# Three kinds of work change engine in a fused windowed-attention, MLP and attention kernel

## The chip, the cores and the metric

One core of a Trainium2 chip runs the whole kernel. The metric is the device time of one execution in microseconds: before, 8928.1 us as the median of 3 runs (8922.54 to 8929.63). Engines: PE is TensorE, DVE is VectorE, ACT is ScalarE, POOL is GpSimd, SP is SyncE, which here issues all transfers.

## The reference

Sixteen images of 64 channels and 56x56 positions (3136 tokens) pass two layers; all arithmetic is in float32.

```python
def layer0(x):                      # windows of 7x7 = 49 tokens, 8 heads of 8 channels
    h = window_cosine_attention(x)  # q, k = x @ qkv_w.T + qkv_b, each divided by its norm,
                                    # softmax(q k^T * scale + bias), times v, projection
    h = relu(group_norm(x + h))
    m = group_norm(h)
    m = relu(m @ w1.T + b1) @ w2.T + b2      # 64 -> 256 -> 64
    return relu(group_norm(h + m))

def layer1(x):                      # 4 heads of 16 channels, over all 3136 tokens
    q, k, v = split(w_qkv @ x)
    attn = softmax(q^T k * 16 ** -0.5)       # 3136 x 3136 for every head and image
    return w_proj @ (attn v) + x
```

## The kernel before

**The second layer is the bulk.** It is done head by head, and for each head in two halves of the queries: 8 stages an image. A stage walks over 25 tiles of 128 keys. For each tile PE computes four score blocks (128 keys x 392 queries, "score", L1251), ACT exponentiates each into a ring of 8 (L829), and PE adds the four into the weighted sums of the values ("weigh", L1263), which gather in one PSUM bank over the stage. Three PSUM banks take turns for the scores. When a stage's last tile is weighed, its sums are copied from the bank to SBUF ("copy", `copy_half`, L1051) and SP stores them ("store"); the first weigh of the next stage waits for that copy.

**The shift.** The softmax needs each query's maximum. A pass of its own computes the scores of queries against keys, 128 x 784 at a time ("max", L1110), and DVE reduces each block (L891). After the last of a stage, `shift_pieces` negates the maximum (L1034) and splits it into three bfloat16 pieces by five small operations in a chain (L1037, L1038, L1039, L1040, L1042). PE transposes the pieces into a row ("shift", L1119), DVE copies the row out (L901), and SP sends it with three transfers to three spare rows of the stacked queries. The first score of the stage waits for these. So the maxima of a stage are found while the stage before it is running.

**The first layer of the next image** runs in between. Its queries and keys ("qk") come from PE (L1125); their bias is added from PSUM to SBUF (L908, four blocks of 128 x 784), POOL squares them (L712), PE sums the squares per head ("sum", L1134), and norms, window scores, softmax, projection, group norms and MLP follow. The second layer's queries and keys are kept as three bfloat16 pieces, stacked along the contraction, for all of this.

**What sets the order.** Nothing is scheduled at run time: each engine has one fixed list of steps an image, executed in order, with semaphores between engines. PE's list is a string of letters (`IMAGE_ORDER` for the 15 images of the loop, `LAST_ORDER` for the last one; s is a score, M a max, W a weigh, H a shift). `follow` (L241) plays these letters against a table of durations (`PARTS`) and places each other engine's steps in the order in which they come up. All first-layer blocks, maxima and shifts share two slots of PSUM banks in turn: PE must wait until the block two before is emptied. A program is thus: setup and the first image's first layer, a loop of 15, the last image, and a tail that finishes its output.

Of the kernel before, what the change touches and what calls it, by code (L numbers as in the profile page):

```python
# [60 lines left out]
SHIFT_PIECES = 1400  # L61
# [21 lines left out]
def at(kind, i=0, j=0, k=0):  # L83
    return Step(kind, i, j, k)
# [106 lines left out]
def maxima_needs(maxima, stages):  # L191
    needs = {at("max", *m): [] for m in maxima}
    for n, stage in enumerate(stages):
        needs[at("shift", stage)] = [(at("max", *STAGE_MAXIMA[stage][-1]), None)]
        if n:
            needs[at("shift", stage)].append((at("shift", stages[n - 1]), None))
        first = at("max", *STAGE_MAXIMA[stage][0])
        if stage in (0, 6) and first in needs:
            needs[first].append((at("stack", stage // 2 if stage == 0 else 3), None))
    return needs  # L200
# [11 lines left out]
    "MssMsMsssMWssMsMssWMssMssMWMsssMsMssWMMssWsssMsMssWMsMssWMsssMsMWMsssMsMWMsssMsqqqqsssMWMsMMsssWuMMWMMsssHMsssWs"  # L212
    "WssppssMWssMMsssMWMssMsssMssMWMsvskkWssspsssWMsWsssMstWMsssMstkksssWWoMMsssMsssWMstWsMsstkkssssWoMMssWssMsstvsss"
    "MWMsstkksssWWMssMsssMWosssMMsWsMssstMssWsMktWsssMksssWssMWMsssossMWMsssMsWMssstMWsssMMssWsMssMssWMssMsWssMMsWsss"
    "psssMWHssMssMWMsssjksWsssMWMssstssMWMsssMWMsskvWjsssMssostMssWMMWssMssMsstkksssWWsMsMsssMWMsssMMsssMWMsssWMsssMW"
    "ssMsosssMtssMWMMWsMsstMssWMkkssWsssvWsssMssossMMsWttssMWoMsMsssMMsWMsjsjsssMsWMMsWgssMsMssWssWsgssMHsssMMsssWWMM"
    "sssMsssMWMsssMssMWWMsssFMssWsMssMssMWgsssMMssWgsMssMWMsssMssMWssMMsWsMMsMssMssMWMWMsssMMsssMWsMssaassMsMWMMsssMW"
    "MsssMWMsssMWMsssMMWsMsMsMsssMWMsssbssWsMsMWMsssaassWHMsssaasWsMMsWsssMMsWsssMbsMssWMsssMWMsssMsMsWMsMsssWsMMsssW"
    "sMssMsWMsssMWMssMssMsssMWMsMssWMssMWMsssaassMWMsssMWMssMssWMsssMWMssbbsssMWssMsMWsssgMsssMWMMsssMsWsssWsMssMWMss"
    "MsssMWgssHsMssMWssMMsWMsssMMssWssMMsssWMsszzssWMsssMWMMsssMsWsMssMsWMssMsWssMssMWsssMMssWMsssMWssMsMssWssMMsssWM"  # L220
    "ssMWsMssMWsMMsssMWssMMssWMsssMMsssMWsMssMWsMssMWMssMssssWsssMsMWsMssMsWMsssMWMssMssMWMsssMsszzsssWWMyHsssMMssWMs"
    "ssMWsssMMssWssMsMsWMsssMWssMMsssWMsssMWsMssMWMssMsssMssMWMssMWsMssMssMWMsssMWsssMMssWMsssMWsssMMssWssMMsssWssMWs"
    "ssMWssMMsssWssMMssWsMssMWMsssMssMssMWMWMssyysMsssMWssMMssWMsssFHssWsMMsssWssMMsssWMMsssWMMsssWssMMsssWMsssMWsssM"
    "MssWsMssMsWMsssMWsssMMssWsMssMsWMssMsWssMMssWsMssMWssMMsssWssMsMsWsMssMssWsssWssMsMssWsssMWssMMsssWssMHssWssMsWs"
    "ssMMssWsMssMssWMMsssWssMMsssWssMsMWW")
LAST_ORDER = (
    "MMsssMsssMWMssMssMWMssMssMssWsMMssWsssMMssWsMssMsWMssMWssMssMssMWMsssMWMsssMsMssWMMsssWMssMssWsMssWsMsssMWMsssMW"
    "MsssMsMWHssMMsssWMMsssMWssMsMsWMsssMssMssMWssMMsWssMssMWMsssMWMsssMMsssMWMssMWsssMMssWMsssMWsMssMWsMsssMsMssWMsM"
    "ssWssMMssWMsssMWsssMMssWMsssMWsssMMssWssMssWsssMWsHssMMsssWMssMsWMsssMWssMMsssWMsssMWssMMsssWMsssMWsMsMssWsssMMs"
    "sWsMssMsWMsssMWssMMsssWMsssMWssMMssWsssMMssWssMMsssWsMsMssWMssMsWMssMsWssMMsssWMssMWssMssMssMsWMssMssWWssMssMssM"  # L230
    "sWMssMWMsssFMsssWMssMsWsssMMssWMsssMWHsssMMssWsMssMWssMsMssWMssWsssMMssWsssMMssWsMssWsMMssWsssMMsssWMsssMWsMsMss"
    "WsssMMssWMsssMWsssMMssWsssMMsWsssMMsWsssMMsWsssMWsssMMssWssMsWsMMssWsssFsssMWMsssMWsssMMssWssMWsssHMssMsWssMWssM"
    "MsssWssMMssWsssMMsWsssMsMsWMsssMWssMMsssWssMMsssWMssWssMMsssWssMMsssWsMWssMMsssWssMMssWssMsMsWsMssMWsssMMssWsMss"
    "sMWssMMsssWssMMssWssMsMsWMsssWssMssWsssHMsMssWMssMsWMssMWsssMMssWssMsMsWsMssMsWssMMsssWMssMWsMsssMWsssMMssWssMsM"
    "ssWMsssMWsssMMssWMsssMWsssMMssWsMsssMWMsssMWssMsMssWMssMWsssMMssWsssMMssWsssMMssWsMWssMMsssWssMMsssWMsssMsWsssWs"
    "MssMsWHssMMsssWMsssMWssMsMssWMsssMWssMMsssWMsssMWsssMMssWssMMsWsMssMWsssMMssWsssMMssWsssWssMMsssWMsssMWssMMsssWM"
    "ssMsWssMMsssWssMMsssWMssMsWssMMsssWssMMsWssWssMMsssWssMMsssWMssMssWsssWsssHssWsssWsssssWsssWsssssWssssWsssWsssss"
    "WsssWsssssWsssWsssssWsssWsssssWsssWssssWsssssWsssWsssssWsssWsssssWsssWsssssWsssWsssssWsssWsssssWsssWsssssWW")


def follow(needs, letters, slot=0):  # L241
# [16 lines left out]
    for _ in tasks:  # L258
# [25 lines left out]
        else:  # L284
            offered[e].remove(n)
            duration += SHIFT_PIECES * (kind == "max" and step[1:] == STAGE_MAXIMA[step.i][-1])
# [32 lines left out]
def attention_mlp_kernel(nc, x, qkv0, qkv0_b, logit_scale, table, rel_index, proj0, proj0_b, gn1_w, gn1_b,  # L319
# [10 lines left out]
    with ctx:  # L330
# [3 lines left out]
        def sem(name):  # L334
# [92 lines left out]
        s_max_filled, s_max_taken, s_max_pieces, s_shift_rows, s_shift_copied, s_shift_loaded = (sem(n) for n in (  # L427
            "max_filled", "max_taken", "max_pieces", "shift_rows", "shift_copied", "shift_loaded"))
# [8 lines left out]
        s_dve_chain, s_shift_chain = sem("dve_chain"), sem("dve_shift_chain")  # L437
# [243 lines left out]
        def _(pl):  # L681
# [19 lines left out]
            def step(it, b):  # L701
# [23 lines left out]
                elif it.kind == "wsum":  # L725
# [4 lines left out]
                                            .broadcast_to([128, 16, WTOK]), ALU.mult).then_inc(s_win_probs, 1)  # L730
                elif it.kind == "piece_l":
# [9 lines left out]
                elif it.kind == "vcopy":  # L741
# [7 lines left out]
                    nc.gpsimd.tensor_copy(v_all[:, h, :, 0:D1], v_staged[:, 0:TILES, h, :]).then_inc(s_v_copied, 1)  # L749

# [12 lines left out]
        def _(act):  # L763
# [7 lines left out]
            def step(it, b):  # L771
# [53 lines left out]
            def weight_exp(u, b):  # L825
                act.wait_ge(s_scores, b * UNITS + u + 1)
                if u >= EXP_RING and u % 4 == 0:
                    act.wait_ge(s_pv_done, b * QUADS + u // 4 - 1)
                nc.scalar.activation(exps(u), PS[:, u % SCORE_BANKS, 0:GTOK], ACT.Exp,  # L829
                                     scale=D1 ** -0.5).then_inc(s_exps, 1)  # L830

# [10 lines left out]
        def _(dve):  # L842
# [26 lines left out]
            def step(it, b):  # L869
# [17 lines left out]
                if it.kind == "max":  # L887
# [5 lines left out]
                    if (stage, tile, pair_) == STAGE_MAXIMA[stage][-1]:  # L893
                        dve.wait_ge(s_max_taken, max_count(it, b))
                        shift_pieces(stage, b + 1 if stage == 0 else b)
# [7 lines left out]
                elif it.kind == "qk":  # L903
                    if it.i == 0 and not isinstance(t, int):
                        for h in range(H1):
                            dve.wait_ge(s_stacks[h], t * 192)
                    dve.wait_ge(s_qk_product, t * 4 + it.i + 1)
                    nc.vector.tensor_scalar(both_sides(tok_qk, it.i), slot(), bqk0, None, ALU.add)\  # L908
                      .then_inc(s_qk_biased, 1)
# [7 lines left out]
                elif it.kind == "copy":  # L917
                    copy_half(it.i, b)
# [103 lines left out]

            def shift_pieces(stage, image):

                m = [0]
                t0, t1 = STAGE_TILES[stage % 2]
                nt = t1 - t0

                def part(ins):
                    m[0] += 1  # L1030
# [306 lines left out]
```

## Time and profile before

| | |
|---|---|
| median of 3 runs | 8928.1 us |
| profiled execution, its own time | 8930.8 us |
| its span, first to last instruction | 8928.7 us |
| PE busy | 8444.4 us (95%) |
| DVE busy | 7493.6 us (84%) |
| ACT busy | 6326.0 us (71%) |
| POOL busy | 835.1 us (9%) |
| mean granted clock of PE | 0.98 |

Busy time is the union of an engine's recorded instructions. For PE the recorded ends are modelled and neighbouring matmuls overlap, so a busy PE may still be waiting between them. The chain goes back from the last instruction, at each step to what released it, and so tells on which engine's work the end depended. Where a line number is given, it is that of the kernel before; the changed kernel's numbers are up to 40 higher.

### The profile page before, as it was taken

The numbers are of one execution on the slowest core, as the hardware profiler recorded it, in microseconds if no ns is written. First come the engines' busy times: TensorE is split into PE (matmuls) and PEld (weight loads), VectorE is DVE, ScalarE is ACT, GpSimd is POOL, SyncE is SP. The second block draws the span as 40 slices with busy tenths as digits, with TensorE's granted clock in tenths as the row PEclk, the third lists the DMA queues.
The fourth block names the chain that finished last, engine by engine and source line by source line (L and its number), as shares of the span: only waits on it lengthen the run. The fifth ranks groups of instructions, "written<-read, shape, count | busy, mean of one in ns | idle before, by whom it ended". The sixth has DMA issues, their size and how long they took to land.

```text
span 8928.7 us, 373040 instructions
## 1 busy us (share of the span) xinstructions
PE 8444.4 (95%) x145926; PEld 4093.4 (46%) x145926; DVE 7493.6 (84%) x9622; ACT 6326.0 (71%) x13874; POOL 835.1 (9%) x676
## 2 busy tenths in 40 slices
PE   4799999999999999999999999999999999999997
PEld 2344444444444444444444444444444444444443
DVE  3788888888888888888888888888888888888885
ACT  1377677776767777677776777767777776777776
POOL 3110101001010010101101010010100101010000
PEclk8799999999999999999999999999999999999998
DMA  1201102020110201102011110201102011020110
GB/s 32 40 14 27 27 20 37 12 38 18 28 28 15 41 15 27 27 13 42 14 26 27 23 34 12 42 17 25 28 15 40 15 27 27 13 43 13 29 23 19
DMA packets 123209, 226.00 MB, mean 25 GB/s; under 512 B 57218, under 2 KB 89090, under 8 KB 121354
## 3 DMA queue, kind: packets, MB, share of 16 engines
q1 hardware_dynamic: 121490, 201.52, 12.4%
q8 instruction: 1269, 20.79, 1.0%
q14 instruction: 450, 3.69, 0.1%
HBM read 67.50 MB, written 42.73 MB: 12 GB/s over the span
## 4 chain that ended last, share of the span: by engine, by line
PE 76%; DVE 12%; issue 5%; SPq 3%; DMA 3%; ACT 1%; DVEq 0%; POOL 0%; POOLq 0%; ACTq 0%
PE PS L1251 22%; PE PS L1110 21%; PE PS L1263 20%; DVE small L891 7%; PE PS L1151 3%; PE PS L1171 3%; DVE small L930 2%; PE PS L1203 1%; DMA tok_unit<-in_query_ident 1%; PE PS L1141 1%; PE PS L1212 1%; SPq L619 1%; PE PS L1160 1%; PE PS L1182 1%; DVE win_scores L933 1%
## 5 line engine op out<-in xcount | busy, mean ns | idle before, releaser
L829 ACT ACTIVATE exps<-PS 128x392 f32<-128x392 f32 x12800 | 5502.0, 500 | 2087.5 <-PE PS L1251 1659.7
L891 DVE TENSOR_REDUCE small<-PS 128x1 f32<-128x784 f32 x6400 | 5878.1, 966 | 698.8 <-PE PS L1110 662.2
L1110 PE MATMUL PS<-k_stack,q_stack 96*32 96x392 bf16 x51200 | 3250.9, 334 | 225.5 <-DVE small L891 85.1
L1251 PE MATMUL PS<-q_stack,k_stack 99*32 99x392 bf16 x51200 | 3397.4, 333 | 26.9 <-ACT exps L829 12.6
L1263 PE MATMUL PS<-exps,v_all 128*32 128x392 f32 x25600 | 2687.4, 495 | 1.2 <-issue 1.0
L1251 PEld LDWEIGHTS PS<-q_stack,k_stack 99*32 99x32 bf16 x51200 | 1349.1, 95 | 1782.3 <-ACT exps L829 1033.2
L1110 PEld LDWEIGHTS PS<-k_stack,q_stack 96*32 96x32 bf16 x51200 | 1193.6, 96 | 1774.9 <-DVE small L891 967.6
L1263 PEld LDWEIGHTS PS<-exps,v_all 128*32 128x32 f32 x25600 | 749.6, 110 | 333.4 <-ACT exps L829 48.5
L729 POOL TENSOR_TENSOR win_scores<-win_scores,small 128x784 f32<-128x784 f32 x256 | 384.2, 1502 | 1860.0 <-DVE small L942 1860.0
L930 DVE TENSOR_REDUCE small<-PS 128x16 f32<-128x784 f32 x256 | 247.5, 967 | 182.6 <-PE PS L1151 181.2
L1151 PE MATMUL PS<-kmask,tok_unit 113*64 113x392 f32 (+1 forms) x2048 | 375.4, 502 | 16.5 <-DMA tok_unit<-in_query_ident 15.7
L781 ACT ACTIVATE win_probs_t<-PS 98x1024 f32<-98x1024 f32 x256 | 260.4, 1023 | 129.0 <-PE PS L1171 126.9
L776 ACT ACTIVATE win_scores<-win_scores 128x784 f32<-128x784 f32 x256 | 220.3, 861 | 140.1 <-DVE win_scores L933 139.0
L1171 PE MATMUL PS<-ident_f,win_scores 128*98 128x128 f32 x2048 | 283.4, 285 | 25.4 <-POOL win_scores L729 25.2
L933 DVE TENSOR_TENSOR win_scores<-PS,small 128x784 f32<-128x784 f32 x256 | 249.4, 974 | 31.6
L1171 PEld LDWEIGHTS PS<-ident_f,win_scores 128*98 128x98 f32 x2048 | 222.5, 131 | 99.5 <-DVE small L891 42.5
L941 DVE TENSOR_REDUCE small<-win_scores 128x16 f32<-128x784 f32 x256 | 244.7, 956 | 0.0
L1151 PEld LDWEIGHTS PS<-kmask,tok_unit 113*64 113x64 f32 (+1 forms) x2048 | 132.8, 134 | 195.6 <-issue 117.8
L715 POOL TENSOR_TENSOR small<-small,vec 128x1 f32<-128x1 f32 x48 | 26.4, 549 | 2029.0 <-DVE small L976 2029.0
L734 POOL TENSOR_TENSOR piece_l<-tok_h,tok_qk 128x784 bf16<-128x784 f32 x64 | 106.7, 1678 | 932.3 <-ACT tok_qk L823 932.3
L749 POOL COPY v_all<-v_staged 128x400 f32<-128x400 f32 x64 | 31.3, 519 | 1730.1 <-DVE o_st L1051 947.1
L1182 PEld LDWEIGHTS PS<-win_probs_t,win_v 98*32 98x32 f32 x8192 | 103.2, 110 | 60.2 <-issue 32.7
(113 smaller groups left out, 3044.9 us busy)
## 6 DMA issues: line engine op xcount, KB each, us to landing
q_stack<-tok_qk SPq DMA_DIRECT2D x320, 98.0 KB, 3.7
k_stack<-tok_qk SPq DMA_DIRECT2D x320, 98.0 KB, 4.2
kmask<-tok_unit SPq DMA_DIRECT2D x1024, 12.2 KB
att<-scratch_att SPq DMA_DIRECT2D x68, 196.0 KB
z_half<-scratch_z SPq DMA_DIRECT2D x34, 392.0 KB, 6.3
inv_sums<-scratch_rden SPq DMA_DIRECT2D x272, 49.0 KB, 2.1
scratch_att<-o_st SPq DMA_DIRECT2D x512, 26.0 KB
out<-inv_sums SPq DMA_DIRECT2D x68, 196.0 KB, 2.7
```

Of the source, the lines that this page charges most:

```text
L729: nc.gpsimd.tensor_tensor(S3, S3, rden[:, 16 * half:16 * half + 16].unsqueeze(2) .broadcast_to([128, 16, WTOK]), ALU.mult).then_inc(s_win_ ...
L781: nc.scalar.activation(win_probs_t[0:2 * WTOK, 2 * half:2 * half + 2, :], PS[0:2 * WTOK, it.bank:it.bank + 2, :], ACT.Copy)\
L829: nc.scalar.activation(exps(u), PS[:, u % SCORE_BANKS, 0:GTOK], ACT.Exp, scale=D1 ** -0.5).then_inc(s_exps, 1)
L891: nc.vector.tensor_reduce(max_parts[:, n_:n_ + 1], slot(), op=ALU.max, axis=AX.XY)\
L930: link(nc.vector.tensor_reduce(top, scores, op=ALU.max, axis=AX.X, negate=True))
L933: nc.vector.tensor_tensor(pair(win_scores, half).rearrange("p (a h m) -> p a h m", a=2, m=WTOK), scores, top.unsqueeze(3).broadcast_to([12 ...
L941: link(nc.vector.reduce_sum(den[:, sl], S3, axis=AX.X))
L1110: last = mm(PS[32 * r:32 * r + 32, it.bank + j, 0:GTOK], q_stack[0:STACK, stage // 2, q0:q0 + 32], k_stack[0:STACK, stage // 2, chunk * GT ...
L1151: last = mm(PS[64 * (w % 2):64 * (w % 2) + m, it.bank + i // 2, 0:GTOK], tok_unit[0:CH + WTOK, q0:q0 + m], kmask[0:CH + WTOK, :, w * WTOK: ...
L1171: last = nc.tensor.transpose(PS[0:2 * WTOK, it.bank + p, q * 128:(q + 1) * 128], win_scores[:, c0:c0 + 2 * WTOK], ident_f32[:])
L1251: last = mm(PS[32 * r:32 * r + 32, u % SCORE_BANKS, 0:GTOK], k_stack[0:STACK + SHIFT, h, k0:k0 + 32], q_stack[0:STACK + SHIFT, h, c * GTOK ...
L1263: last = mm(PS[32 * j:32 * j + 32, PV_BANK, 0:GTOK], v_all[:, stage // 2, kt, :], exps(4 * quad + j), start=(kt == 0), stop=(kt == TILES - 1))
```

## The change

Three kinds of work change engine. The bias of queries and keys goes from DVE (`tensor_scalar`) to ACT (an Identity activation with a bias). The copy of the weighted sums goes from DVE to ACT. Of the shift's small operations the negated maximum stays on DVE; the split into pieces becomes a step of its own on POOL ("pieces"), in four operations where there were five: the last piece is written by the subtraction itself. PE's letters are new throughout; the letter counts, and so PE's instructions, are the same. The durations in the table that `follow` uses are changed for the moved parts.

```diff
-    "max": (("PE", 334), ("DVE", 884)), "shift": (("PE", 160), ("DVE", 220), ("SP", 2260)),
-    "copy": (("DVE", 560),), "store": (("SP", 1240),),
+    "max": (("PE", 334), ("DVE", 884)), "pieces": (("POOL", 1500),), "shift": (("PE", 160), ("DVE", 220), ("SP", 2260)),
+    "copy": (("ACT", 400),), "store": (("SP", 1240),),
-    "qk": (("PE", 660), ("DVE", 1040), ("POOL", 1450)), "sum": (("PE", 1320), ("DVE", 570)),
+    "qk": (("PE", 660), ("ACT", 720), ("POOL", 1450)), "sum": (("PE", 1320), ("DVE", 570)),
-        needs[at("shift", stage)] = [(at("max", *STAGE_MAXIMA[stage][-1]), None)]
+        needs[at("pieces", stage)] = [(at("max", *STAGE_MAXIMA[stage][-1]), None)]
+        needs[at("shift", stage)] = [(at("pieces", stage), None)]
 IMAGE_ORDER = (
-    "MssMsMsssMWssMsMssWMssMssMWMsssMsMssWMMssWsssMsMssWMsMssWMsssMsMWMsssMsMWMsssMsqqqqsssMWMsMMsssWuMMWMMsssHMsssWs"
+    "sMMssssMsMMsssWsMMWssMssMWMssMssMsWssMMsWssMsMsssWsMWssMsssMMMMsssWMsssMqqqsMssWMqWMMssMsssuvMsWMWssssssWsHMppsM"
...
@@ POOL
+            def shift_pieces(stage, count):
...
+                wait_apart(pl, s_max_negated, count)
+                nc.gpsimd.tensor_copy(high, value).then_inc(s_shift_chain, 1)
+                pl.wait_ge(s_shift_chain, (count - 1) * 3 + 1)
+                nc.gpsimd.tensor_tensor(rest, value, high, ALU.subtract).then_inc(s_shift_chain, 1)
+                wait_apart(pl, s_shift_chain, (count - 1) * 3 + 2)
+                nc.gpsimd.tensor_copy(middle, rest).then_inc(s_shift_chain, 1)
+                pl.wait_ge(s_shift_chain, (count - 1) * 3 + 3)
+                nc.gpsimd.tensor_tensor(low, rest, middle, ALU.subtract).then_inc(s_max_pieces, 1)
@@ ACT
+                elif it.kind == "qk":
...
+                    act.wait_ge(s_qk_product, t * 4 + it.i + 1)
+                    nc.scalar.activation(both_sides(tok_qk, it.i), PS[:, it.bank:it.bank + 2, 0:GTOK], ACT.Identity,
+                                         bias=bqk0).then_inc(s_qk_biased, 1)
...
+            def copy_half(stage, b):
+
+                act.wait_ge(s_pv_done, (b * STAGES + stage + 1) * TILES)
...
+                nc.scalar.activation(o_st[:, stage % 2, :], PS[:, PV_BANK, 0:GTOK], ACT.Copy).then_inc(s_out_copied, 1)
```

Where it shows in the engines' lists (rows marked ISA are waits):

DVE, first image period of the loop, from the last maximum of stage 1 on. Before:

```order
L894 ISA
L1034 TENSOR_REDUCE small<-small 128x12
L1032 ISA
L1037 CAST neg_pieces<-small 128x12
L1032 ISA
L1038 TENSOR_TENSOR small<-small,neg_pieces 128x12
L1032 ISA
L1039 CAST neg_pieces<-small 128x12
L1032 ISA
L1040 TENSOR_TENSOR small<-small,neg_pieces 128x12
L1032 ISA
L1042 CAST neg_pieces<-small 128x12
```

Now, from the negation (L932) on; L927 is a maximum, L948 the norms' reciprocal, L940 the copy of the transposed row:

```order
L930 ISA
L932 TENSOR_REDUCE small<-small 128x12
L926 ISA
L927 TENSOR_REDUCE small<-PS 128x1
L947 REGISTER_ALU
L948 RECIPROCAL tok_h<-tok_h 128x392
L937 ISA
L939 ISA
L940 COPY neg_rows<-PS 36x128
```

The five piece operations between the negation and the next work are gone.

POOL, after the fourth square of the same image: the scaling of the finished sums, a doubling of the values' input, then the windows' normalised probabilities (L729). Before:

```order
L740 TENSOR_TENSOR att<-att,inv_sums 128x784
L720 ISA
L499 ISA
L723 COPY x_tw<-x_w 128x784
L728 ISA
L729 TENSOR_TENSOR win_scores<-win_scores,small 128x784
```

Now (numbers of the new file: L743 scaling, L724 doubling, L761 to L767 the pieces):

```order
L743 TENSOR_TENSOR att<-att,inv_sums 128x784
L721 ISA
L500 ISA
L724 COPY x_tw<-x_w 128x784
L500 ISA
L761 CAST neg_pieces<-small 128x12
L762 ISA
L763 TENSOR_TENSOR small<-small,neg_pieces 128x12
L500 ISA
L765 CAST neg_pieces<-small 128x12
L766 ISA
L767 TENSOR_TENSOR neg_pieces<-small,neg_pieces 128x12
```

The pieces of stage 1 stand behind the scaling and the doubling, each with its own wait ahead of it.

ACT, at the end of stage 0, from the exponential of the stage's last but one tile block on. Before, exponentials and the copy of transposed probabilities (L781) only:

```order
L826 ISA
L829 ACTIVATE exps<-PS 128x392
L826 ISA
L828 ISA
L829 ACTIVATE exps<-PS 128x392
L780 ISA
L781 ACTIVATE win_probs_t<-PS 98x1024
```

Now, from the stage's last exponential on:

```order
L856 ACTIVATE exps<-PS 128x392
L853 ISA
L855 ISA
L856 ACTIVATE exps<-PS 128x392
L861 ISA
L863 ISA
L866 ACTIVATE o_st<-PS 128x392
L853 ISA
L856 ACTIVATE exps<-PS 128x392
```

One exponential of the next stage goes first, then the copy with its two waits, and the further exponentials stand behind it.

## Rows read from the trace of the kernel before

**Rows 1.** The page: busy time (1), shares of the chain (4).

```profile
PE 8444.4 (95%) x145926; PEld 4093.4 (46%) x145926; DVE 7493.6 (84%) x9622; ACT 6326.0 (71%) x13874; POOL 835.1 (9%) x676
PE 76%; DVE 12%; issue 5%; SPq 3%; DMA 3%; ACT 1%; DVEq 0%; POOL 0%; POOLq 0%; ACTq 0%
```

**Rows 2.** Line L916: duration min/median/max, first and last start; its second start.

```profile
L916 DVE RECIPROCAL tok_h<-tok_h x16: 2580/2583/2603, 107.4 to 7977.6; 128x392 f32<-128x392 f32 x16
...
408.85 2.58 DVE L916 RECIPROCAL tok_h<-tok_h 128x392 f32<-128x392 f32 x1
```

**Rows 3.** Windows: one period, and the last image with the end.

```profile
2028.97:2569.50 540.53, 522.25 (x9117) 254.26 (x9117) 466.69 (x600) 394.24 (x866) 49.25 (x41) 0.99 0.13 25
8470.00:8929.00 459.00, 404.00 (x7447) 187.87 (x7435) 321.61 (x399) 337.64 (x800) 7.92 (x5) 0.94 0.09 22
```

**Rows 4.** Windows of 20 us in one image.

```profile
2010.00:2030.00 20.00, 16.99 (x241) 6.90 (x242) 19.53 (x26) 10.93 (x22) 9.51 (x8) 1.00 0.24 54
2270.00:2290.00 20.00, 20.00 (x317) 8.91 (x313) 13.88 (x20) 15.32 (x33) 0.00 (x0) 1.00 0.01 3
```

**Rows 5.** The chain in the first of them: start us, us, what.

```profile
...
2014.40 1.05 DVE tok_qk L908
...
2022.46 1.64 DVE neg_pieces L1037
```

**Rows 6.** Groups by line, shapes together: what leaves DVE, and L891 (busy us, mean ns, idle before).

```profile
L891 DVE TENSOR_REDUCE small<-PS 128x1 f32<-128x784 f32 x6400 | 5878.1, 966 | 698.8 <-PE PS L1110 662.2
L908 DVE TENSOR_SCALAR tok_qk<-PS,vec 128x784 f32<-128x784 f32 x64 | 63.7, 1030 | 20.0 <-PE PS L1125 18.4 <-DMA k_stack<-tok_qk 0.5
L1051 DVE COPY o_st<-PS 128x392 f32<-128x392 f32 x128 | 71.5, 558 | 62.0 <-PE PS L1263 62.0
L1037 DVE CAST neg_pieces<-small 128x13 bf16<-128x13 f32 (+1 forms) x128 | 31.4, 245 | 4.4
L1038 DVE TENSOR_TENSOR small<-small,neg_pieces 128x13 f32<-128x13 f32 (+1 forms) x128 | 38.4, 300 | 4.4
L1039 DVE CAST neg_pieces<-small 128x13 bf16<-128x13 f32 (+1 forms) x128 | 22.2, 174 | 4.4
```

**Rows 7.** DVE and POOL in order of time: start us, us, instruction.

```profile
2022.46 1.62 DVE L1037 CAST neg_pieces<-small 128x12 bf16<-128x12 f32 x1
...
2127.49 0.18 DVE L1037 CAST neg_pieces<-small 128x13 bf16<-128x13 f32 x1
2127.70 0.17 DVE L1038 TENSOR_TENSOR small<-small,neg_pieces 128x13 f32<-128x13 f32 x1
...
2016.37 5.84 POOL L712 TENSOR_TENSOR tok_h<-tok_qk 128x784 f32<-128x784 f32 x4
2022.17 1.88 POOL L740 TENSOR_TENSOR att<-att,inv_sums 128x784 f32<-128x784 f32 x1
```

**Rows 8.** Groups by line and shape: ACT's nearest operations.

```profile
L799 ACT ACTIVATE win_scores<-PS,vec 128x784 f32<-128x784 f32 x64 | 55.5, 922 | 6.4 <-PE PS L1203 4.3
L786 ACT ACTIVATE tok_qk<-PS 128x392 f32<-128x392 f32 x128 | 63.6, 497 | 36.7 <-PE PS L1182 36.1
```

**Rows 9.** Waits: us in total, times, longest.

```profile
DVE o_st L1051 <- PE PS L1263: 62.0, 47, 40.7
```

**Rows 10.** POOL's nearest operations: one line's spread, then groups.

```profile
L712 POOL TENSOR_TENSOR tok_h<-tok_qk x64: 1489/1492/1496, 93.2 to 7969.5; 128x784 f32<-128x784 f32 x64
...
L715 POOL TENSOR_TENSOR small<-small,vec 128x1 f32<-128x1 f32 x48 | 26.4, 549 | 2029.0 <-DVE small L976 2029.0
L723 POOL COPY x_tw<-x_w 128x784 f32<-128x784 f32 x64 | 53.6, 837 | 413.4 <-PE PS L1160 411.4
L708 POOL COPY x_w<-x_in 128x392 f32<-128x392 f32 x64 | 34.0, 540 | 583.8 <-DMA x_in<-in_x 583.4
```

**Rows 11.** The chain where PE runs freely: start us, us, what.

```profile
...
2000.33 0.33 PE PS L1251 x8
2000.67 0.66 PE PS L1263 x8
```

More of the change, by code:

```diff
@@ L217 @@
[L217 to L221, printed above, removed]
@@ L285, in follow @@
             offered[e].remove(n)
-            duration += SHIFT_PIECES * (kind == "max" and step[1:] == STAGE_MAXIMA[step.i][-1])
+            duration += NEGATE * (kind == "max" and step[1:] == STAGE_MAXIMA[step.i][-1])
         free[e] = begin + duration
@@ L426, in attention_mlp_kernel @@
         s_stacks = [sem(f"stacks_loaded{h}") for h in range(H1)]
[L427 to L428 removed]
+        s_max_filled, s_max_taken, s_max_negated, s_max_pieces, s_shift_rows, s_shift_copied, s_shift_loaded = (sem(n) for n in (
+            "max_filled", "max_taken", "max_negated", "max_pieces", "shift_rows", "shift_copied", "shift_loaded"))
         s_scores, s_exps, s_pv_done, s_out_copied, s_out_stored = (sem(n) for n in (
@@ L730, in step @@
                                             .broadcast_to([128, 16, WTOK]), ALU.mult).then_inc(s_win_probs, 1)
+                elif it.kind == "pieces":
+                    shift_pieces(it.i, shift_count(it, b))
                 elif it.kind == "piece_l":
@@ L749, in step @@
                     nc.gpsimd.tensor_copy(v_all[:, h, :, 0:D1], v_staged[:, 0:TILES, h, :]).then_inc(s_v_copied, 1)
+            def shift_pieces(stage, count):
+                t0, t1 = STAGE_TILES[stage % 2]
+                nt = t1 - t0
+                high, middle, low = (neg_pieces[:, pc * nt:(pc + 1) * nt] for pc in range(3))
+                value, rest = neg_max[:, t0:t1], neg_rest[:, t0:t1]
+                wait_apart(pl, s_max_negated, count)
[6 more added lines that the diff above has]
+                nc.gpsimd.tensor_tensor(low, rest, middle, ALU.subtract).then_inc(s_max_pieces, 1)
             for it in PROLOGUE["POOL"]:
@@ L817, in step @@
                     weight_exp(it.i, b)
+                elif it.kind == "qk":
+                    if it.i == 0 and not isinstance(t, int):
+                        for h in range(H1):
+                            act.wait_ge(s_stacks[h], t * 192)
+                    act.wait_ge(s_qk_product, t * 4 + it.i + 1)
+                    nc.scalar.activation(both_sides(tok_qk, it.i), PS[:, it.bank:it.bank + 2, 0:GTOK], ACT.Identity,
+                                         bias=bqk0).then_inc(s_qk_biased, 1)
+                elif it.kind == "copy":
+                    copy_half(it.i, b)
                 elif it.kind == "norms":
@@ L830, in weight_exp @@
                                      scale=D1 ** -0.5).then_inc(s_exps, 1)
+            def copy_half(stage, b):
+                act.wait_ge(s_pv_done, (b * STAGES + stage + 1) * TILES)
+                if stage == 0:
+                    act.wait_ge(s_out_stored, b * 512 + STORED)
+                else:
+                    act.wait_ge(s_out_stored, (b * STAGES + stage - 1) * 64 + STORED)
+                nc.scalar.activation(o_st[:, stage % 2, :], PS[:, PV_BANK, 0:GTOK], ACT.Copy).then_inc(s_out_copied, 1)
             for it in PROLOGUE["ACT"]:
@@ L894, in step @@
                         dve.wait_ge(s_max_taken, max_count(it, b))
-                        shift_pieces(stage, b + 1 if stage == 0 else b)
+                        t0, t1 = STAGE_TILES[stage % 2]
+                        nc.vector.tensor_reduce(neg_max[:, t0:t1], max_parts[:, t0 * PAIRS:t1 * PAIRS]
+                                                .rearrange("p (t q) -> p t q", q=PAIRS), op=ALU.max, axis=AX.X,
+                                                negate=True).then_inc(s_max_negated, 1)
                 elif it.kind == "shift":
@@ L902, in step @@
                                           PS[0:3 * (t1 - t0), it.bank, 0:64].bitcast(bf16)).then_inc(s_shift_copied, 1)
[L903 to L909, printed above, removed]
                 elif it.kind == "sum":
```

75 lines of the change are left out of this document (27 added, 48 removed).

## The prediction

> **What bounds the kernel now.** I read the page first: TensorE (PE) is busy 95% of the span, VectorE (DVE) 84%, ScalarE (ACT) 71%, GpSimd (POOL) 9%. The reader should not stop at 95%: the chain that ended last runs through PE for only 76% of the span and through DVE for 12% [rows 1]. PE is recorded as busy in much time in which it really waits, as for a bank that DVE has yet to empty.
>
> Then the windows. L916 runs once an image; from its second start (408.85) to its last (7977.6) are 14 periods, so one image takes 540.6 us [rows 2]. In one such period PE is busy 522.3, DVE 466.7, ACT 394.2, POOL 49.3; in the last 459 us, the last image and the end, DVE is at 321.6, 70% [rows 3]. So it is the 15 images of the loop where this change can earn.
>
> Inside the period DVE's load is uneven. Of two windows of 20 us, in the first, where the biases of queries and keys and one set of shift pieces run, DVE is busy 19.5 and PE only 17.0; in the other PE is busy 20.0 and DVE 13.9 [rows 4]. The chain in the first runs through a bias (L908, 1.05) and through a piece (L1037, 1.64) [rows 5]. Work taken off DVE in such a place shortens the path; where PE is full it does not.
>
> **The change, part by part, for one image.**
>
> Removed from DVE. Four biases at 1.030 us: 4.1. Eight copies of the weighted sums at 0.558: 4.5. Eight sets of five piece operations (the negated maximum stays): L1037 takes 0.245, L1038 0.300, L1039 0.174 and the other two as much, so 1.07 a set and 8.5 in all [rows 6]. In a set they start every 0.21 us [rows 7], 0.035 more than they last, so five gaps add 0.17 a set, 1.4 in all. Sum: 18.5 us of DVE's 466.7.
>
> How much of that reaches the end? From below: DVE is busy 84% of the span and on the chain for 12%, one part in seven [rows 1]; a seventh of 18.5 is 2.6. From above: all 18.5. The visible idle of PE in a period is 540.5-522.3 = 18.3 [rows 3]. I take two thirds, 12.4, nearer the top, because the biases (4.1) and one set of pieces (1.62 and four more at 0.21: 2.5) lie in the stretch where DVE is full [rows 4, 7], and because DVE works through a queue of maxima of 0.966 each [rows 6]: time taken away anywhere in a backlog is found again at the maximum that PE waits for. What is late next is PE itself.
>
> One page to weigh here. By its busy time PE could give back at most the 18.3, less what the turn of the loop costs. The Trainium skill, "Trainium Kernel Development and Optimization" (Performance Expectations), says that matmul busy time is a bad measure of the distance to the limit because matmuls are pipelined. By that rule the slack is larger than 18.3 and the whole 18.5 could come back; the trace agrees in so far as 95% busy stands beside 76% on the chain.
>
> Added to ACT. A bias there reads 128x784 from PSUM with a bias column like L799: 0.92; a copy has L786's shape: 0.497 [rows 8]. That is 4x0.92 + 8x0.497 = 7.7 us on an engine that has 540.5-394.2 = 146 us idle in the period [rows 3]. Behind each copy stand the exponentials of the next stage, and PE may run only three score banks ahead; the copy waits for the last weighing of its stage. DVE's copy waited 62.0 us over 47 times, one of them the 40.7 at the end: some 0.46 each [rows 9]. Wait and copy are 0.96 a stage, 7.7 an image; with the biases 11.4 at most if none were hidden. Below nothing by 1.0 at most, since the two operations are 0.11 and 0.06 shorter than on DVE (4x0.11 + 8x0.06). I take 0: ACT's idle, over a quarter of the period, covers it; without that cover it is the 11.4.
>
> Added to POOL. Four small operations a stage, each waiting for the one before. Nothing like them is in the trace on POOL. Nearest rows: copies of 392 and 784 columns take 0.540 and 0.837, so 0.76 ns a column and 0.24 without columns; the one-column power of L715 takes 0.549 [rows 10]. From below DVE's 0.174, from above 0.549: 0.7 to 2.2 a set. I take 0.3 with the wait, 1.2 a set, near the copies. POOL's own time does not matter (49 of 540). What matters is when the set ends: PE stands at the transposition until then, and all its later matmuls behind it. In the new order PE does, from the last maximum of a stage to the transposition, 8 scores, 3 weighings and 1 maximum in stage 1; the other seven stages have 11 scores or more. Two scores take 0.33 and a weighing 0.66 [rows 11], a maximum has as many matmuls as two scores: stage 1 has 3.6 us of cover. Needed after PE's last maximum: DVE's 0.97 for it and some 0.2 for the negation, then 1.2 on POOL, 2.4; plus one or two maxima of DVE's backlog. So stage 1 may stall about 1 us, the rest nothing: 1 us an image; bounds 0 and 16 (2 at each of eight stages). POOL's queue adds to this in stage 1: the pieces now stand behind the four squares, the scaling (which waits for the spread of the inverse sums) and a doubling (which waits for PE's values). In the trace the scaling started as the last square ended, 2022.2 [rows 7], so its transfer had landed; then 1.88, 0.84 and 1.2 put the end of the pieces 3.9 us behind the last square [rows 7, 10], while PE, released by the same square, has the sum, the values and the 3.6 to do.
>
> A second page to weigh. L1037 took 1.62 where 0.18 is usual, and ended just as POOL's scaling did (2024.08 against 2024.05) [rows 7]. The Trainium skill, "SBUF — State Buffer" (SBUF: two separate sides), says that DVE operations of certain kinds and a GpSimd operation hold a shared port pair exclusively for a whole instruction, and the trace agrees in that place. By that rule POOL's pieces may now wait behind a DVE operation instead: in stage 1 DVE's reciprocal (L916, 2.58 [rows 2]) comes just after, and if it counted, PE would lose some 1 us an image more, 15 in all, and the sum would be 8772. By the rows POOL never lost: L712 lies between 1.489 and 1.496 in all its 64 runs [rows 10]. I keep the rows' answer.
>
> PE's new order issues the same instructions; what it does to changes of shape and stops I cost at nothing either way, its gain being inside the two thirds. Outside the loop DVE has 30% idle, so nothing is gained there, and ACT's two last copies add 1 us at most: 0.
>
> Sum: -12.4 + 1.0 = -11.4 an image, times 15 = -171 us. The profiled execution took 8930.8 (span 8928.7 and 2.1 around it), 2.7 above the median of the three runs, 8928.1. 8930.8 - 171 = 8760; against the median 8757.
>
> **Rivals.**
>
> All of it: DVE's 18.5 comes back whole, with no new stall. 15 x 18.5 = 278: 8650. For it: the backlog of maxima, the full stretch. Against: windows where PE is full already.
>
> Little of it: PE's own work is the limit, and only the seventh that lay on the chain comes back. 15 x 2.6 = 39: 8889. For it: PE busy 95%. Against: 12% of the chain on DVE, whose work still falls by 4%.
>
> ACT in the way: copies and biases stand in front of exponentials that PE needs, 11.4 an image falls on PE and cancels the gain: 8928, no change. For it: three score banks only. Against: 146 us of idle.
>
> Slower: the shift comes too late. POOL's four operations cost like L715, 2.2 a set, and often stand behind a product of 1.5 (L712's kind), 3.7 after the negation; PE stops at the transposition. At 2 us in each of eight stages 16 an image, 240 in all, against 186 gained (15 x 12.4): 8928 + 54 = 8982. It decides from 12.4/8 = 1.55 us a stage. For it: one in-order queue now joins the pieces to transfers and to DVE's sums. Against: seven stages have more cover than stage 1.
>
> That the change does not do what it says can be excluded: the moved operations stand on their new engines in the order.
>
> **How the numbers follow.** Forecast 50% (own range 8680 to 8850), all of it 13%, little of it 12%, ACT in the way 10%, late shift 15%. A measurement of this kernel tells about 0.2%, 18 us, from no change. Faster by more: 50 + 13 + 12 and a tenth of the ACT case, 76%; within: the rest of that case, 9%; slower: 15%. The range for 8 in 10 leaves out a tenth or less at each side: 8640 to 8955.
>
> **What would show it.** Right: a period between L916's starts of about 529; DVE near 448 in it, ACT near 402; DVE's share of the chain clearly under 12%; POOL's pieces at 0.25 to 0.35 each; waits of PE before the transposition under 1 us. Wrong: pieces of over 0.5 us or long waits before the transposition (late shift); ACT idle before the copies that shows as PE waiting for exponentials (ACT in the way); PE well over 80% of the chain and a period of over 535 (little of it).

## The result: slower

| | median us | runs | ratio to before, 95% interval |
|---|---|---|---|
| before | 8925.3 | 4 (8920.9 to 8929.6) | |
| changed | 9008.2 | 4 (8993.5 to 9013.8) | 1.0087 [1.0074, 1.0100] |

The change costs 83 us where 171 less were forecast. The page of the changed kernel, busy time and chain, answers to [rows 1]:

```profile
PE 8508.5 (94%) x145926; PEld 4041.7 (45%) x145926; DVE 7264.9 (81%) x8790; ACT 6431.7 (71%) x14066; POOL 940.6 (10%) x1188
PE 79%; DVE 8%; issue 5%; SPq 3%; ACT 2%; DMA 2%; POOL 1%; DVEq 0%; ACTq 0%; POOLq 0%
```

DVE has shed 229 us of work and a third of its share of the chain, and the end came later all the same. The norms' reciprocal, now L948, marks the images as in [rows 2]; below it one period, the columns as in [rows 3] (length, then the busy time of PE, PEld, DVE, ACT and POOL, the granted clock, the share and rate of the transfers).

```profile
405.31 2.59 DVE L948 RECIPROCAL tok_h<-tok_h 128x392 f32<-128x392 f32 x1
L948 DVE RECIPROCAL tok_h<-tok_h x16: 2591/2593/2602, 106.2 to 8052.6; 128x392 f32<-128x392 f32 x16
2043.31:2590.30 546.99, 526.64 (x9118) 251.14 (x9118) 453.13 (x550) 401.78 (x881) 55.82 (x74) 0.99 0.14 25
```

From 405.31 to 8052.6 are 14 periods of 546.2 us, against 540.6: 5.6 an image, 84 in 15. The whole loss is in the loop. DVE is down by 13.6 in a period (466.69 to 453.13; 18.5 were to leave it), ACT up by 7.5 (394.24 to 401.78, forecast 7.7). PE's visible idle time is 20.4 where it was 18.3, so most of the loss stands inside its recorded busy time.

The moved work is as cheap as forecast. Groups of ACT and POOL (busy us, mean ns, idle before), answering to [rows 6, 8 and 10], and one set of pieces in order of time:

```profile
L866 ACT ACTIVATE o_st<-PS 128x392 f32<-128x392 f32 x128 | 63.6, 497 | 35.9 <-PE PS L1263 34.2
L841 ACT ACTIVATE tok_qk<-PS,vec 128x784 f32<-128x784 f32 x64 | 58.5, 915 | 67.6 <-PE PS L1125 66.0
L763 POOL TENSOR_TENSOR small<-small,neg_pieces 128x13 f32<-128x13 f32 (+1 forms) x128 | 26.9, 210 | 10.5 <-POOL neg_pieces L761 0.3
```

```profile
2042.65 0.20 POOL L761 CAST neg_pieces<-small 128x12 bf16<-128x12 f32 x1 [1.45 <-DVE small L932]
2042.93 0.21 POOL L763 TENSOR_TENSOR small<-small,neg_pieces 128x12 f32<-128x12 f32 x1
2043.27 0.20 POOL L765 CAST neg_pieces<-small 128x12 bf16<-128x12 f32 x1
2043.55 0.21 POOL L767 TENSOR_TENSOR neg_pieces<-small,neg_pieces 128x12 bf16<-128x12 f32 x1
```

Four operations of 0.2, done 1.1 us after they start. The last of them ran beside the reciprocal (2043.31 to 2045.90) in 0.21 us, and no piece operation took over 0.218 in the whole run: the case that the prediction priced at 15 us, POOL behind DVE, did not happen. So neither "ACT in the way" nor the late shift can be read here by price. What did grow is a wait. These rows are waits of the loading of weights (PEld; us in all, times, longest), which stands for PE's place in its stream. Before:

```profile
PEld PS L1251 <- ACT exps L829: 1033.2, 3779, 0.7
PEld PS L1110 <- DVE small L891: 967.6, 2964, 6.2
```

Changed:

```profile
PEld PS L1251 <- ACT exps L856: 1157.2, 4017, 1.0
PEld PS L1110 <- DVE small L927: 910.6, 2597, 2.9
```

Scores wait 124 us longer for exponentials, maxima only 57 less for DVE. At the transposition PE waited 0.6 us at most (`PE PS L1119 <- DVE small L927: 9.0, 15, 0.6`), so the shift is not late in the new order either. And DVE's freed time has become idle time: the group of the maxima (last columns: idle before, what ended it), to be held against L891 in [rows 6], where DVE waited 662.2 for PE; and the same as a wait, with its count and the longest.

```profile
L927 DVE TENSOR_REDUCE small<-PS 128x1 f32<-128x784 f32 x6400 | 5906.8, 968 | 1084.7 <-PE PS L1110 1044.5
```

```profile
DVE small L927 <- PE PS L1110: 1044.5, 1334, 12.0
```

### The profile page after: what moved, and what is told of

The parts are those of the page before. It is cut to its first block, busy times and chain, and to the rows that moved or that the text cites. A ratio compares the mean times of both kernels' runs of the same rounds, so it can differ in the third digit from the quotient of the medians.

```text
span 9008.3 us, 373032 instructions
## 1 busy us (share of the span) xinstructions
PE 8508.5 (94%) x145926; PEld 4041.7 (45%) x145926; DVE 7264.9 (81%) x8790; ACT 6431.7 (71%) x14066; POOL 940.6 (10%) x1188
## 3 DMA queue, kind: packets, MB, share of 16 engines
q8 instruction: 1269, 20.79, 1.0%
## 4 chain that ended last, share of the span: by engine, by line
PE 79%; DVE 8%; issue 5%; SPq 3%; ACT 2%; DMA 2%; POOL 1%; DVEq 0%; ACTq 0%; POOLq 0%
PE PS L1251 22%; PE PS L1110 21%; PE PS L1263 21%; DVE small L927 6%; PE PS L1151 4%; PE PS L1171 3%; SPq L620 2%; PE PS L1182 1%; PE PS L1160 1%; PE PS L1141 1%; PE PS L1212 1%; ACT exps L856 1%; PE PS L1203 1%; DMA scratch_att<-o_st 1%; DVE small L960 1%
## 5 line engine op out<-in xcount | busy, mean ns | idle before, releaser
L927 DVE TENSOR_REDUCE small<-PS 128x1 f32<-128x784 f32 x6400 | 5906.8, 968 | 1084.7 <-PE PS L1110 1044.5
L1110 PE MATMUL PS<-k_stack,q_stack 96*32 96x392 bf16 x51200 | 3216.2, 335 | 133.1 <-DVE small L927 95.2
L1263 PE MATMUL PS<-exps,v_all 128*32 128x392 f32 x25600 | 2687.5, 495 | 5.3 <-ACT exps L856 3.6
L1251 PEld LDWEIGHTS PS<-q_stack,k_stack 99*32 99x32 bf16 x51200 | 1330.8, 95 | 1952.1 <-ACT exps L856 1157.2
L1110 PEld LDWEIGHTS PS<-k_stack,q_stack 96*32 96x32 bf16 x51200 | 1160.6, 96 | 1706.5 <-DVE small L927 910.6
L1263 PEld LDWEIGHTS PS<-exps,v_all 128*32 128x32 f32 x25600 | 744.5, 110 | 337.6 <-ACT exps L856 84.7
L761 POOL CAST neg_pieces<-small 128x13 bf16<-128x13 f32 (+1 forms) x128 | 25.1, 196 | 2604.2 <-DVE small L932 2604.2
L1182 PE MATMUL PS<-win_probs_t,win_v 98*32 98x49 f32 x8192 | 123.3, 208 | 40.1 <-issue 29.8
```

The source lines that it names most:

```text
L927: nc.vector.tensor_reduce(max_parts[:, n_:n_ + 1], slot(), op=ALU.max, axis=AX.XY)\
L1110: last = mm(PS[32 * r:32 * r + 32, it.bank + j, 0:GTOK], q_stack[0:STACK, stage // 2, q0:q0 + 32], k_stack[0:STACK, stage // 2, chunk * GT ...
L1251: last = mm(PS[32 * r:32 * r + 32, u % SCORE_BANKS, 0:GTOK], k_stack[0:STACK + SHIFT, h, k0:k0 + 32], q_stack[0:STACK + SHIFT, h, c * GTOK ...
L1263: last = mm(PS[32 * j:32 * j + 32, PV_BANK, 0:GTOK], v_all[:, stage // 2, kt, :], exps(4 * quad + j), start=(kt == 0), stop=(kt == TILES - 1))
```

## The experiments

All were timed in rounds beside the kernel before. Differences are between the medians of the kernel and of the kernel before in the same call; a ratio whose interval holds 1 is no difference. The change is two things, moved work and a new order of PE's letters, so the first four take these apart.

**E1 and E2: the moves without the new order, the new order without the moves.** E1 is the changed kernel with the three old order strings; E2 the kernel before with the three new ones.

```diff
E1: the changed kernel with
- PROLOGUE_ORDER, IMAGE_ORDER, LAST_ORDER of the changed kernel
+ PROLOGUE_ORDER, IMAGE_ORDER, LAST_ORDER of the kernel before
E2: the kernel before with the same lines, - and + exchanged
```

> All three moves of the changed kernel, with TensorE's letters of the kernel before (8925). Theory 'order' (the moves free VectorE as forecast, the new letters lose more than that): 8700 to 8880 us, TensorE's stalls at maxima well under the changed kernel's. Theory 'engines' (the copies and biases on ScalarE hold up the exponentials, the letters do not matter): 8990 to 9030 us, like the changed kernel, with scores stalled.

> The kernel before with the changed kernel's letters for TensorE and nothing moved. Theory 'order': 9030 to 9150 us, slower than the changed kernel (9008), because the letters lose and VectorE is not relieved. Theory 'engines': about 8925 us, as before.

E1: 8954.1, ratio 1.0038 [1.0025, 1.0052], 31 above. E2: 9137.4, 1.0242 [1.0228, 1.0256], 214 above. The new order loses with the moves (54 more than E1) and far more without them, for which it was not made. But the moves by themselves lose too, and that neither theory had. The two also show what the moves are worth in the new order: from 214 above to 83, 131 us.

**E3 and E4: one move each, old order.** E3 has only the pieces on POOL, E4 only the copies on ACT.

> The kernel before with its letters, only the shift pieces moved to GpSimd (10 us of VectorE an image). Theory 'order': 8800 to 8900 us. Theory 'engines': at or under 8925 too, since ScalarE is not touched; it does not tell the two apart but gives the part's own worth. If the transposition came late it would be over 8940.

> The kernel before with its letters, only the copies of the weighted sums moved to ScalarE. Theory 'order': 8870 to 8925 us (4.5 us of VectorE an image, two thirds of it back, times 15, is 45). Theory 'engines': 8950 to 9010 us, the exponentials behind each copy come late.

E3: 8911.3, 0.9986 [0.9977, 0.9995], 12 below. E4: 8961.1, 1.0048 [1.0032, 1.0063], 38 above. E3 misses the range of the theory "order" and E4 lies in that of "engines": the copies are the loss. Since PE runs its old list in E4, its trace can be laid over the one of before. The longest new stop of PE is at a maximum in stage 3, about 1.35 us an image. DVE, then POOL there in E4:

```profile
2239.00 1.45 DVE L990 TENSOR_TENSOR small<-small,vec 128x1 f32<-128x1 f32 x1
2240.80 2.74 DVE L902 TENSOR_REDUCE small<-PS 128x1 f32<-128x784 f32 x3
...
2238.57 1.87 POOL L740 TENSOR_TENSOR att<-att,inv_sums 128x784 f32<-128x784 f32 x1 [3.96 <-DMA inv_sums<-scratch_rden]
```

The same in the kernel before:

```profile
2239.53 0.15 DVE L981 TENSOR_TENSOR small<-small,vec 128x1 f32<-128x1 f32 x1
2240.49 1.86 POOL L740 TENSOR_TENSOR att<-att,inv_sums 128x784 f32<-128x784 f32 x1 [5.36 <-DMA inv_sums<-scratch_rden]
```

The group norm's product of one column, 0.15 us, takes 1.45 and ends with POOL's scaling, as L1037 did in [rows 7]. The rule of the port pair that the prediction quotes from the Trainium skill's "SBUF — State Buffer" (SBUF: two separate sides) covers this too, and the trace agrees with its 1.45 us. Before, the scaling's transfer landed just after the product; in E4 the scaling starts 1.9 us sooner (1.4 against the product), and the maxima behind the product come 1.3 us late. Why the transfer lands sooner was not traced.

**E5 and E6: keep the two apart.** POOL's scaling waits for the group norm; E5 is E4 with this, E6 is E1 with it.

```diff
                     k, f = it.i, finish(it.i, b)
+                    if k == 1 and not isinstance(t, int):
+                        pl.wait_ge(s_gn_affine, t * 3 + 2)
                     pl.wait_ge(s_att_loaded[k], b * 32 + 32)
```

> Copies alone on ACT, in the old order, and POOL's second scaling of the sums waits for the second group norm's affine step on DVE, so that the two can't meet. Theory collision: the copies' loss (38 us over before) comes from that one meeting, 1.35 us at one maximum of each of 15 images and about 0.6 in its wake, 29 us in all; the kernel then stands 0 to 18 us above before. Rival, copies in the way of exponentials: the loss stays, 30 to 45 us above before.

> All three moves in the old order with the same wait on POOL. Theory collision: from 31 us above before it falls by 25 to 32, to between 3 below and 8 above. Rival, the moves themselves cost: 25 to 35 us above before.

E5: 8939.3, 1.0012 [1.0003, 1.0021], 13 above: 26 of the 38 are gone. E6: 8924.0, 0.9997 [0.9988, 1.0006]: 34 are gone and nothing is left of the 31. The theory "collision" holds. Its price is more than the 1.35 us, and the windows show one reason (all columns as in [rows 3], the granted clock third from the end). E4, then E5:

```profile
2235.00:2245.00 10.00, 8.27 (x144) 3.56 (x140) 9.86 (x13) 6.83 (x15) 1.87 (x1) 0.93 0.13 28
2245.00:2255.00 10.00, 9.75 (x152) 4.34 (x148) 7.97 (x9) 6.47 (x15) 0.00 (x0) 0.90 0.01 2
```

```profile
2235.00:2245.00 10.00, 9.33 (x180) 4.05 (x172) 9.93 (x14) 7.66 (x16) 1.89 (x1) 1.00 0.14 33
2245.00:2255.00 10.00, 9.68 (x160) 4.16 (x152) 8.16 (x10) 7.01 (x15) 0.00 (x0) 1.00 0.01 2
```

PE, held up in the first window, is granted 0.93 and 0.90 of its clock in the two, 1.00 without the meeting: (0.07 + 0.10) x 10 = 1.7 us of full speed, so 3.4 us at 1.2 GHz in place of 2.4. That is not so in every image: over the same 40 us of the 14 images of E4's loop the granted clock is 1.00 in seven, 0.96 in six and 0.91 in one, so 0.9 us of full speed on average. The measured price is 26 / 15 = 1.7 an image, less than stall and clock added; how far they lie over one another was not measured.

**E12: only take work off DVE.** In the old order, biases and copies of 8 columns and one copy in place of the five piece operations. That leaves work out (the bias and the sums of most columns, the pieces' split), gives it to nobody, and is the prediction's main term by itself.

> The kernel before in its own order, with work left out on DVE and given to nobody: biases and copies of 8 columns in place of 784 and 392, and one copy in place of the five piece operations. Some 14 to 15 of the 18.5 us that the change took off DVE are gone in each image, with no load on another engine. The prediction's step (two thirds come back): 9.7 us an image, 145 us below before. Rival (the freed time turns into DVE waiting for PE): 5 to 30 us below before.

8909.5, 0.9978 [0.9969, 0.9987], 19 below: 1.3 us an image. The period and the maxima's group:

```profile
2028.00:2566.70 538.70, 520.40 (x9109) 253.89 (x9102) 453.75 (x568) 395.30 (x867) 49.26 (x41) 0.99 0.14 25
L891 DVE TENSOR_REDUCE small<-PS 128x1 f32<-128x784 f32 x6400 | 5881.0, 966 | 796.7 <-PE PS L1109 758.5
```

DVE does 12.9 us less in a period (466.69 to 453.75), a tenth of which comes back; its wait for PE grew from 662.2 to 758.5. The rival holds, in the old order.

**E8: pieces and biases, no copies.** Old order, POOL and ACT as in the change, the copies on DVE.

> Pieces on POOL and biases on ACT, copies left on DVE, old order. Theory, DVE's time is worth little in this order: pieces alone stood 12 us below before and the biases add nothing, 5 to 15 below. Rival, time freed where DVE is full comes back (the prediction's step): the biases give two thirds of 4.1 us in 15 images, 41, so 45 to 55 below.

8913.0, 0.9982 [0.9973, 0.9991], 14 below: the biases add nothing to E3, though they lie where DVE is full [rows 4].

**E7 and E11: two visible stalls of the new order taken away.** Both start from the changed kernel and touch only the loop's letters.

```diff
E7
- ...WssMsssMMMMsssWM...   ...MssMMWMMsssMMMWMsss...
+ ...WssMsMsMsMsMssWM...   ...MsMsMWMsMsMsMMWMsss...
E11 (o: products L1182, j: projection)
- ...WMssMWsosssMkksssW...   ...MsssMWMssossMjsssMWMW...
+ ...WMssMWssssMkksossW...   ...MsssMWMssssMosssMWMjW...
```

> The changed kernel, with scores put between the maxima in two places of the loop's order in stage 0 where three or four maxima stand side by side; all else as changed. Theory bursts: those maxima wait 0.5 to 0.84 us each for a bank, 3.0 us an image, and this is the new order's loss; 35 to 45 us less than the changed kernel, 40 to 50 above before. Rival, the stall only moves to the scores that follow: within 12 us of the changed kernel, 70 to 88 above before.

> The changed kernel with two letters of the loop's order moved: the products of L1182 for windows 3 and 7 run some 50 and 35 instructions later, the projection behind the latter with it. Theory instruction supply: both stalls (1.26 and 0.87 us an image, 32 us in all) go mostly; 20 to 32 us less than the changed kernel, 50 to 62 above before. Rival, the new order is short of work for PE there and the stall moves on to the next wait: within 9 us of the changed kernel.

E7: 8999.2, 72 above before, against 83 unbroken. E11: 9001.6, 73 above. The theories miss; the rivals (the stall moves on) fit, E11 at the edge of its 9 us. The intervals of both (1.0067 to 1.0094) overlap the changed kernel's, so even the 10 us are not clear of noise. E11 rests on this place in the changed kernel, where PE stops inside one run of 64 small products:

```profile
2148.10 0.86 PE L1182 MATMUL PS<-win_probs_t,win_v 98*32 98x49 f32 x60
2150.22 0.28 PE L1182 MATMUL PS<-win_probs_t,win_v 98*32 98x49 f32 x4 [1.26 <-issue]
```

Its waits, changed kernel, then E11:

```profile
PE PS L1182 <- issue: 29.8, 32, 1.5
```

```profile
PE PS L1182 <- issue: 1.2, 1, 1.2
```

29 us of stops are gone and some 10 at most came back.

**E9, E10 and E16: are those stops a matter of places in the program?** They wait for no semaphore. The profile has a queue of instructions (packets, MB, share of 16 engines' span):

```profile
q8 instruction: 1269, 20.79, 1.0%
```

These are packets of 16 KB, each taking 0.010 x 16 x 9008 / 1269 = 1.1 us, and 80 an image for PE's 18,236 matmuls and loads (the period above) and the waits between them, so some 250 instructions in one. The two stops an image in L1182 end 120 to 150 instructions after such a packet starts, and 1.2 to 1.5 us after it has landed. The Trainium skill, "Runtime: NRT & Kernel Launch" (Instruction fetch mechanics), has blocks of 16 KiB, 256 instructions, and calls the cost of crossing one mostly hidden; the trace agrees on the size, and on "mostly" with two such stops to 80 packets an image. These runs put more instructions ahead, in setup: E9 in the kernel before, E10 in the changed one, E16 in E8.

```diff
+            for _ in range(75):      # E10: 120, E16: 11
+                mm(PS[:, 7, 0:1], w_p0c..., bv0, start=True, stop=True)
             mm(PS[:, 7, 0:1], w_p0c..., bv0, start=True, stop=True)
```

> The kernel before, with a one-column product of the setup repeated 75 times at the start of TensorE's program, so that all its later instructions stand 150 places further on; the order and everything else is as before. Theory instruction supply: PE runs dry for 1 to 1.5 us where the 64 small products of L1182 (128 instructions in 0.9 us) fall into the 140 instructions behind the start of a packet of the instruction queue; before has at most one such place, after this shift seven of eight would be, 10 us an image if none is hidden; 60 to 155 us slower than before. Rival, the stalls come from the semaphores of the new order and not from places in the program: within 9 us of before.

> The changed kernel with the same product repeated 120 times, 240 places further on; order and engines as changed. Theory instruction supply: the stalls in L1182 of 1.26 and 0.87 us fall to about 1.0 and 0.8 and two weaker ones go, 0 to 2 us an image, so 5 to 30 us less than the changed kernel, 52 to 77 above before. Rival, no effect of places: within 9 us of the changed kernel.

E9: 8926.5, 1.0004 [0.9995, 1.0013]. E10: 9042.8, 1.0130 [1.0114, 1.0145], 115 above. Both miss the theory, E9 lies where its rival said, and the expectations rested on a wrong size: the traces have two matmuls for each such product, so with their loads the shifts were 300 and 480, which is 44 and 224 more than whole 256s. The first reciprocal came 8 us later in E9 (107.4 to 115.4) and 27 in E10 (106.2 to 133.1). By the periods of the traces (539.69 for 540.63, 546.53 for 546.24) E9's 15 images are 14 us shorter (10 by the medians and the 8) and E10's 4 longer. In E10 the stop in window 3 stands 3 scores further on, as 224 (32 short of 256) would put it. The last run was to tell whether 256 is the period:

> Pieces on POOL and biases on ACT in the old order, and a one-column product of the setup repeated 11 times, which puts PE's later instructions 44 places on. The shift of 300 places in e9 (44 more than 256) took 0.95 us off each image of the loop, 14 us, and cost 16 us at the start for its 75 products. Theory, stops go with places of period 256: 11 products cost about 2 us and the gain is the same 14, on top of the 14 of the two moves: 20 to 30 us below before. Rival, the gain of e9's loop was chance or needs all 300: 8 to 16 us below before.

8902.2, 0.9969 [0.9958, 0.9981], 28 below, as the theory said, and the best of all. (The 16 us at the start that its expectation takes from E9 are not in the trace: it shows 8.) Its interval overlaps E8's a little, but its period too is shorter, 538.82 for 540.01. Places do matter, by some 14 us; they don't explain 83. Nor is it stops in L1182 that went, 3.2 us in all in the kernel before: where the 14 us arise was not found.

**E13 to E15: in which part of an image does the new order lose?** Both orders have used the same letters at letter 820, so halves can be joined; E13 to E15 are E6 (moves, old order, scaling held) with these loops:

```diff
E13: old[:820] + new[820:]
E14: new[:820] + old[820:]
E15: new[:120] + old[119:]  (less its first v, which the new start has had)
```

> All three moves and the wait of POOL's second scaling; the loop's order is the old one up to letter 820 (in stage 4) and the new one behind it, where both have used the same letters. By the stalls counted in the changed kernel the second half holds about 2 us an image of the new order's loss: 15 to 45 us above before. Rival, the loss arises in the first half only: within 10 us of before.

> The other half: the new order up to letter 820 and the old one behind it, else as the run before. By the counted stalls of stages 0 to 3 3.7 us an image and about 1 us of added changes of shape: 40 to 75 us above before. Rival, the loss is spread evenly over the image: 35 to 45 above before here and in the other half alike.

> The new order for the first 120 letters alone (stage 0 up to the first four products behind the spread), the old one for the rest, else as the two runs before. Theory stage 0 (rows of maxima, six scores in a row while PE waits for the shift): 25 to 50 us above before. Rival, the loss comes from the first layer's blocks that are laid out differently in stages 1 to 3: within 12 us of before.

| | above before | ratio |
|---|---|---|
| E13 | 16 | 1.0018 [1.0009, 1.0027] |
| E14 | 65 | 1.0071 [1.0058, 1.0085] |
| E15 | 29 | 1.0031 [1.0019, 1.0043] |

The parts add up: with E6 at -3, the start costs 32, the rest of the first half 36, the second half 19 (each to some 10 us), 87 in all for the 86 between E6 and the changed kernel. The first 120 letters, 8% of the order, hold over a third. The first 50 us of three images, E6, then E15:

```profile
1439.00:1489.00 50.00, 47.09 (x693) 21.61 (x697) 37.73 (x43) 32.91 (x68) 11.40 (x14) 0.91 0.39 79
1978.20:2028.20 50.00, 46.57 (x677) 21.56 (x679) 37.18 (x42) 32.60 (x67) 11.34 (x14) 0.90 0.39 79
2518.90:2568.90 50.00, 44.79 (x677) 21.12 (x681) 37.12 (x43) 32.43 (x67) 11.37 (x14) 0.93 0.40 79
```

```profile
1445.50:1495.50 50.00, 45.45 (x656) 20.39 (x657) 35.46 (x40) 30.87 (x63) 12.36 (x15) 0.90 0.40 79
1987.80:2037.80 50.00, 45.53 (x657) 20.20 (x657) 35.70 (x40) 30.80 (x63) 12.30 (x15) 0.91 0.38 78
2530.60:2580.60 50.00, 45.87 (x654) 20.30 (x655) 34.97 (x39) 30.86 (x63) 12.43 (x15) 0.88 0.39 78
```

In the same time PE does 656 matmuls in place of 682 on average (the letters differ, so this is rough), and DVE and ACT do less as well: none of the three has more to do than in E6. Which waits for which is not shown.

The clock has a part in it. At the turn of the loop PE stops once for over 3 us. Stretches of 30 us around that stop, one image of E6, then one of E15:

```profile
2514.00:2544.00 30.00, 24.54 (x419) 12.22 (x414) 21.53 (x25) 16.82 (x39) 1.10 (x3) 0.89 0.47 95
1982.80:2012.80 30.00, 24.14 (x376) 10.35 (x368) 19.99 (x25) 15.34 (x36) 1.59 (x3) 0.83 0.50 97
```

Of 14 images E6 has 0.89 in ten and 0.83 in four, E15 0.83 in thirteen and 0.77 in one, the changed kernel 0.83 in thirteen: with the new start PE stays at 1.2 GHz longer. On average E15 is granted 0.047 less than E6, which over 30 us is 1.4 us of full speed an image, so at most some 21 of the 32 us. Why the clock stays down was not tested.

## Why the prediction was wrong

**The step that failed** is "two thirds, 12.4", with its reason that "time taken away anywhere in a backlog is found again at the maximum that PE waits for". E12 measured it in the old order: 12.9 us off DVE gave 1.3 back, a tenth. The three moves themselves, kept from colliding (E6), gave 3 us in all where this step had 15 x 12.4 = 186. The backlog does not last: DVE waits for PE before a maximum 1334 times in the changed kernel, and such a wait swallows what was gained before it. The lower bound, a seventh by DVE's share of the chain [rows 1], came nearest there, and even it was high. But it is no rule either: in the new order the same moves were worth 131 us (E2 to the changed kernel), 8.7 an image, though E2's chain too has only 11% on DVE. There weighings had waited for DVE's copy (`PE PS L1263 <- DVE o_st L1051: 50.5, 32, 1.8`), which the old order never did. What relief is worth hangs on the order. The windows [rows 4] misled: a full DVE in 20 us says that it works, not that its work is what PE waits for. E8 took the biases out of that very window for nothing.

**The second step** is PE's new order, costed "at nothing either way". It costs 86 us over the same moves without their collision (E6), the whole result. That the same instructions are issued said nothing: with the same moves scores wait 1157 us for exponentials against 1054 in E6 (`PEld PS L1253 <- ACT exps L858: 1054.4, 3863, 0.8`, the same two lines of code). Nothing in the rows of before could size it; it deserved bounds and a case of its own instead of a place inside the gain.

**ACT at 0** was nearly right by price: the copies without the collision cost 13 us (E5), 0.8 an image of the 7.7 that was the bound. What the sum missed was an effect on other queues: POOL's scaling started 1.9 us sooner, which put it beside a small DVE operation. The prediction weighed that meeting only for the pieces it would remove, not for places where the change could make a new one. It cost 26 to 34 us in the old order. In the changed kernel the same product never took over 0.62 us, so there it is not the cause.

**The pieces** at 0.3 each and 1.2 a set were right: 0.2, and 1.1 a set. They gain 12 us alone, and in the new order PE waits 0.6 us at most at the transposition, so the late shift, the one rival on the slower side, is out: its sign was right for a reason that did not occur. The 12 us match the 1.62 us of L1037 [rows 7], whose wake at the next maximum went from 1.29 to 0.54 in E3, 0.75 x 15 = 11.

**"What would show it"** asked for a DVE share of the chain under 12%, DVE near 448 and ACT near 402. They came out at 8%, 453 and 402, and the period went up. They show that the work moved (of DVE's 18.5 only 13.6; where the rest stayed was not looked into), not that it mattered. The sign that spoke was the period of over 535; PE's share of the chain, 79%, stayed just short of the "well over 80%" beside it.

**Open.** Of the new order's 86 us the runs place 32 in the first 120 letters, 36 in letters 121 to 820 and 19 behind, but no single pattern accounts for them: rows of maxima (E7) and the stops in L1182 (E11) gave 10 each at most, the clock at the loop's turn some 21 at most. Whether the rest is a few more such places or the wait for exponentials throughout was not settled, so which order would lose nothing is open too.

## What to carry to other kernels

Where engines hand work to one another in a fixed order, a full engine does not mean that its work is what others wait for: here 84% busy and 12% of the chain meant that 13 us of work were worth 1.3 in the old order. In the new one the same moves were worth 8.7 an image, so no share read from one page prices them for another order. Run a move and the order fitted to it apart before trusting either: the moves without the copies gained 14 us in the old order, and the new order lost 86. When an engine gets faster, look which transfers will land sooner and what they will meet.

## What the runs showed of the hardware

A DVE product of one column was held for 1.45 us until a GpSimd product of 784 columns ended. Behind the stop of PE that this made, of about 1.35 us, the clock fell to 1.2 GHz for 3.4 us in the image shown (0.93 and 0.90 over two stretches of 10 us), and not at all in half of the images. PE's instructions come in packets of 16 KB that took 1.1 us each; in runs of 64 products at 14 ns PE stopped, by up to 1.5 us, 120 to 150 instructions after a packet had started. The stops went when the runs were moved by 35 and 50 instructions (E11). Moving all of PE's program by 44 instructions was worth some 14 us in two kernels (E9, E16).
